# Scaling the message sums and adding x: one 64-column VectorE operation per head in place of GpSimd products and 512-column adds

### What is the reference?

```python
ex = exp(alpha_t - m[src])
denom = segment_sum(ex, src)[src]
att = ex / (denom + EPS)                # EPS = 1e-16
msg = att[:, :, None] * h_e[:, dst]
out = segment_sum(msg, src)             # N x (8 heads * 64)

x = x + gnn(layernorm(x))               # the change is in this sum
x = x + ffn(layernorm(x))               # needs mean and variance of the sum
```

### Which lines change?

GpSimd's multiplications by the reciprocals go, and the semaphore `scaled` with them. VectorE waits for its own reciprocals and then, in each block, runs one operation for each of the 8 heads: the 64 columns of the sum times the head's reciprocal (one value on each partition) plus the same 64 columns of x. The semaphore that the statistics wait for is raised by the last of the eight.

```diff
@@ gpsimd
-                pool.wait_ge(rden_ready, 1)
-                for b in range(NB):
-                    row = accs[:, b, :].rearrange("p (h d) -> p h d", h=HEADS)
-                    pool.tensor_tensor(row, row, bcast(rden[:, b, :], 2, D), ALU.mult).then_inc(scaled, 1)
@@ vector
                 dve.reciprocal(flat, flat).then_inc(rden_ready, 1)
                 dve.wait_ge(xback, 32)
+                dve.wait_ge(rden_ready, 1)
                 for b in range(NB + 1):
                     if b < NB:
-                        dve.wait_ge(scaled, b + 1)
-                        dve.tensor_tensor(x_sb[:, b, :], x_sb[:, b, :], accs[:, b, :], ALU.add).then_inc(xadd, 1)
+                        for h in range(HEADS):
+                            cols = slice(h * D, (h + 1) * D)
+                            last = dve.scalar_tensor_tensor(x_sb[:, b, cols], accs[:, b, cols], rden[:, b, h:h + 1],
+                                                            x_sb[:, b, cols], ALU.mult, ALU.add)
+                        last.then_inc(xadd, 1)
                     if b >= 1:
                         dve.wait_ge(xadd, b)
                         dve.bn_stats(st[:, b - 1, :], x_sb[:, b - 1, :]).then_inc(stats, 1)
```

More of the change, by code:

```diff
@@ L1036, in sum_messages @@
         xback, tail_clear, den_clear, den_done = sem("x_back"), sem("x_tail_clear"), sem("den_clear"), sem("den_done")
-        rden_ready, scaled, xadd, stats = sem("rden_ready"), sem("acc_scaled"), sem("x_added"), sem("stats2")
+        rden_ready, xadd, stats = sem("rden_ready"), sem("x_added"), sem("stats2")
         order, first_tile = MSG_ORDER, message_tile
```

### What does the profiler show before the change?

One profiled execution on the slowest core, in us unless ns is written; L12 is line 12 of the kernel. 1 busy time (PEld: TensorE's weight loads), 2 busy tenths in 40 slices (PEclk: granted clock), 3 DMA queues, 4 the chain that ended last, 5 costly groups with the idle time before them and its releaser, 6 DMA issues. The chain is left out here.

```text
span 1526.4 us, 25642 instructions
## 1 busy us (share of the span) xinstructions
PE 1278.7 (84%) x6689; PEld 746.8 (49%) x6764; DVE 1204.9 (79%) x2409; ACT 1013.1 (66%) x2459; POOL 871.9 (57%) x953
## 2 busy tenths in 40 slices
PE   6999939989998999998748999999998065999940
PEld 2455525555555555554424555555554044777730
DVE  8998678999998999999778999999999854122117
ACT  5555417888888898888747889898786033555510
POOL 2200017777777777777527777777775702566520
PEclk9999969999999999999959999999999576999975
DMA  8111128888888888888329877777874093433339
GB/s 232 42 63 70 58 85 231 240 246 242 248 244 249 236 251 250 254 233 245 100 92 334 254 245 233 228 226 226 252 227 138 1 327 142 134 131 133 132 119 345
DMA packets 127712, 295.35 MB, mean 193 GB/s; under 512 B 29090, under 2 KB 45206, under 8 KB 127466
## 3 DMA queue, kind: packets, MB, share of 16 engines
q0 software_dynamic: 62880, 207.55, 45.5%
q1 hardware_dynamic: 62634, 85.29, 16.8%
q10 hardware_dynamic: 2080, 1.05, 0.3%
HBM read 247.91 MB, written 45.92 MB: 192 GB/s over the span
## 5 line engine op out<-in xcount | busy, mean ns | idle before, releaser
L759 POOL DMA_INDIRECT x_sb<-table_d,target x332 | 348.5, 1050 | 106.5 <-issue 73.1
L1157 PE MATMUL m_ps<-msg,hot 128*128 128x512 f32 x672 | 370.3, 644 | 20.6 <-ACT msg L1099 20.6
L1076 POOL DMA_INDIRECT g<-he_d,target x288 | 293.4, 1019 | 119.6 <-issue 70.4
L993 ACT ACTIVATE uv<-ab,raw_a 128x512 f32<-128x512 f32 x336 | 273.7, 815 | 11.2
L918 PE MATMUL gs_ps<-room,hot_t 128*128 x944 | 261.5, 382 | 13.6 <-DVE hot_t L778 8.7
L991 ACT ACTIVATE ab<-d_ps 128x512 f32<-128x512 f32 x336 | 196.1, 584 | 89.8 <-PE d_ps L931 88.2
L785 DVE TENSOR_TENSOR x_sb<-x_sb,gs_ps 128x512 f32<-128x512 f32 x336 | 228.1, 679 | 27.3 <-DMA x_sb<-table_d,target 17.5
L789 DVE TENSOR_TENSOR uv<-uv,ab 128x512 f32<-128x512 f32 x336 | 228.9, 682 | 2.7 <-ACT uv L993 2.5
L1127 DVE TENSOR_TENSOR room<-m_ps,room 128x512 f32 x336 | 228.3, 679 | 1.4 <-PE m_ps L1157 0.4
L931 PE MATMUL d_ps<-ident,x_sb 128*128 128x128 f32 x1344 | 213.8, 282 | 10.9 <-DVE x_sb L785 9.8
L1159 PEld LDWEIGHTS den_ps<-room,hot 128*128 128x128 f32 x672 | 129.5, 193 | 164.6 <-issue 164.6
(11 more groups left out here) (299 smaller groups left out, 1740.1 us busy)
## 6 DMA issues: line engine op xcount, KB each, us to landing
early_d<-early_rows SPq DMA_DIRECT2D x48, 256.0 KB, 4.0
g<-early_d SPq DMA_DIRECT2D x12, 1024.0 KB, 7.3
x_sb<-local_d SPq DMA_DIRECT2D x84, 128.0 KB, 4.3
w_sb<-in_L_ffn_W_dram SPq DMA_DIRECT2D x16, 512.0 KB, 8.0
pair_rows<-pairs_d SPq DMA_DIRECT2D x8, 1024.0 KB, 12.8
x_sb<-table_d,target POOLq DMA_INDIRECT x336, 4.6
table_d<-row POOLq DMA_DIRECT2D x20, 260.0 KB, 2.7
he_d<-he SPq DMA_DIRECT2D x20, 256.0 KB, 2.0
```

What stands on the lines that cost most here:

```text
L759: pool.indirect_dma_start(gd[:, r, t, :], None, table_d, bass.IndirectOffsetOnAxis(ap=k["target"][:, q + t:q + t + 1], axis=0)).then_inc(g ...
L993: act.activation(uv[:, j, c, :], ab[:, j, c, :], ACT.Identity, bias=raw[:, 0, c:c + 1], scale=raw[:, 1, c:c + 1]).then_inc(ur, 1)
L1076: pool.indirect_dma_start(g[:, r, t, :, :, :].rearrange("p c h d -> p (c h d)"), None, he_d, bass.IndirectOffsetOnAxis(ap=k["target"][:, q ...
L1157: pe.matmul(m_ps[:, i % BK, :], hot[:, r, t, :], msg[:, r, t, :, :, :].rearrange("p c h d -> p (c h d)"), start=True, stop=True).then_inc( ...
```

### How fast was the old version?

| | |
|---|---|
| median of 3 runs | 1529.81 us (1527.76 to 1530.44) |
| profiled execution, its time | 1528.27 us |
| profiled execution, its span | 1526.4 us |
| busy share of TensorE, VectorE, ScalarE, GpSimd | 84%, 79%, 66%, 57% |
| end of the reciprocal of the denominators | 1180.87 us |
| end of the last statistics of the block loop | 1212.01 us |
| first aggregate of the next function | 1216.30 us |

### What was expected?

The stretch from reciprocal to last statistics, 31.1 us, was taken as wholly on the path. Eight times 0.267 plus 0.60 us made 2.73 us a block, 54.6 us for twenty, 23 us more: 1552 us, range 1539 to 1557.

### Faster or slower?

Slower: a run takes 0.6% more time than it did.

The kernel after takes 1540.4 us (median of 10 runs, 1535.63 to 1543.64) against 1529.83 us before (median of 10 runs as well): ratio 1.006, 95% interval 1.0044 to 1.0076. It is slower, as forecast, by well under 1% but clear of the noise. The medians are 10.6 us apart where 22 us were forecast: the kernel after lies at the low edge of the range, and the size is what was wrong.

What follows compares the result with a forecast made beforehand.

Steps and rivals of the forecast that it cites:

- Where it acts, and which way: Between last message sum and layer norm, wholly on the path to the end; slower, with chance 0.95.
- The fixed part of a short operation: In the block loop, each 64-column VectorE operation costs 0.20 us beyond 0.067 us for columns, paid 160 times.
- The cheap case of 0.07 us: In the block loop, a fixed part of 0.07 us gives 1.70 us a block, 34 us in all, 3 us more.
- The way to the other side: Short operations overlap, each adding under 0.11 us; block within 1.45 us, kernel near 1529 us; chance of faster 0.02.
- Nothing behind it gives any back: After the block loop, no later stage returns any of the 23 us added there.
- The old pace: In the loop before, a block's 1.45 us is GpSimd's 1.44 us product as much as VectorE's 0.85 + 0.60 us.

### Why was the prediction only half right?

**The outcome.** The kernel became slower, 1540.4 against 1529.83 us, because VectorE now issues 160 operations of 64 columns in place of 20 adds of 512, on a stretch that nothing overlaps. Each of them holds the engine for 0.196 us, of which only 0.067 us are for its columns. The block loop grew from 31.1 to 43.4 us. With the eight operations of a block merged into one of 512 columns (one head's reciprocal for all) the loop took 25.3 us and the kernel 1519.5 us; so it is the number of operations that costs, not the columns nor the multiplication. Against this, GpSimd's products no longer delay the end of the function: 3.7 us came back there, which leaves 8.5 us in the traces.

**Where it acts, and which way: right.** The prediction had the stretch behind the messages wholly on the path, since the layer norm needs all its statistics. In the traces later stages neither hide nor return the difference: from the first aggregate to the end they take 310.1 us before and 309.1 us after.

**The fixed part of a short operation: wrong, 0.20 us predicted, 0.13 us measured.** This is the step that failed. The prediction priced a short operation at 0.067 us for its 64 columns and a fixed part that doesn't depend on the width. It took 7.33 us for ten operations of 512 columns in the last stage, 0.73 us each, subtracted some 0.53 us for the columns (eight times the 0.067 us of 64) and carried 0.20 us over to the short ones. That average mixes two kinds. Rows of the timeline of VectorE in the kernel before, each of a narrow window, show the starts:

```profile
1504.76 1.53 DVE L1679 SCALAR_TENSOR_TENSOR x_sb<-pair_rows,share,x_sb 128x512 f32<-128x512 f32 x2
1505.55 1.42 DVE L1679 SCALAR_TENSOR_TENSOR x_sb<-pair_rows,share,x_sb 128x512 f32<-128x512 f32 x2
1506.21 1.53 DVE L1679 SCALAR_TENSOR_TENSOR x_sb<-pair_rows,share,x_sb 128x512 f32<-128x512 f32 x2
```

The distance is 0.79 us, then 0.66 us. In that stage the kernel makes every second operation wait for the result of the one in front of it; the others don't wait, and start 0.66 us after the one in front. Those are the ones like the eight heads of a block, which don't depend on each other: 0.66 - 0.53 = 0.13 us. The short operations of the kernel after start 0.196 us apart, which is 0.067 + 0.13. With this figure, which the kernel before already showed, the prediction's own sum would have been 8 x 0.197 + 0.60 = 2.18 us a block and 43.5 us for the loop, and it measured 43.4. The mechanism of the loop was right, and this term was 0.07 us too large, 160 times, 11 us.

**The cheap case of 0.07 us: real, but of other operations.** The prediction also named a fixed part of 0.07 us as a bound, with 34 us for the loop. With the constant 1.0 in place of the reciprocal the short operations start 0.136 us apart, a fixed part of 0.07 us, the loop took 33.7 us and the kernel 1528.88 us, the same as before within the noise. The scalar read from memory costs the other 0.06 us. The way to the other side that the prediction named, under 0.11 us for each short operation, was met in neither case.

**"Nothing behind it gives any back": wrong by 3.7 us.** The 4.3 us that VectorE waited between the loop and the next function were in the rows and were taken as constant, without a reason. They were the wait for GpSimd's drain, the instruction at the end of the function in which an engine waits for its own work to be finished: it ended at 1216.0 us, 6.9 us after the last product, while VectorE was done at 1212.0. Without the products the wait is 0.56 us. That this is the cause was shown by putting it back: one fill of 0.10 us on GpSimd after the last block made the wait 6.16 us and, side by side with the kernel after, the span 5.4 us longer (1543.52 against 1536.25 us in the medians).

**The old pace: read as shared, and it was.** The prediction set the old 1.45 us of a block down to the product of 1.44 us as much as to the add and statistics. With the products gone and the adds kept, the add shrank from 0.92 to 0.67 us, a block took 1.19 us, and the kernel 1518.44 us. VectorE had waited by semaphore for one product only, the first, 1.2 us; behind it the products cost it time by making each add longer.

Both misses point the same way: 54.6 us were predicted for the loop where 43.4 came, and 0 for the wait where -3.7 came. By the traces both are needed: the loop's miss of 11.2 us and the wait's of 3.7 us bring the 23.5 us of the sum down to the 8.5 us measured there.

The medians scatter by a few microseconds between sets of runs: they are 10.6 us apart in one and 6.6 us in the other. The intervals of the ratios, 1.0044 to 1.0076 and 1.0026 to 1.0054, are about 6.7 to 11.7 us and 4.0 to 8.3 us, so the 8.5 us explained fit the first and lie just above the second. The cause of the scatter isn't shown. In the profiled executions it isn't the loop, which took 43.39, 43.38, 43.39 and 43.39 us in the four that have the eight operations unchanged; the start of the reciprocal ahead of it moved between 1179.7 and 1182.4 us in all eight, and the time from the first aggregate to the end between 308.7 and 310.1 us.

### What carries over to other kernels?

To price many short operations, take the distance from start to start between operations that don't wait for each other, not the duration (0.274 us here) and not an average over a chain in which every second one waits (0.73 us where 0.66 us holds). Splitting an operation to give each piece its own scalar pays the fixed part for each piece: here the 160 operations cost 19.3 us over 20 plain adds, and the products and the wait that they removed were worth 7.0 and 3.7 us. When work leaves an engine, look as well at who reaches the end of the function last, and when: an engine that has finished its work may still be the one that all wait for.

### What did the runs show of the hardware that was not expected?

GpSimd's drain at the end of this function ended 6.9 us after its last operation, whether that was a gather (1170.48 to 1177.35 us), a product (1209.1 to 1216.0) or a fill of 128x1 (1224.45 to 1231.4); in the kernel with the adds alone and no products, behind a gather, it was 7.2 us (1169.1 to 1176.3). Why it takes this long wasn't tried. In the next function of the kernel before, in which GpSimd issues no transfer, its drain lasts 1.09 us and ends 0.1 us after its last operation, so it is not the same everywhere.

GpSimd and VectorE slowed each other. In the kernel before, GpSimd's first product, with VectorE idle, took 1.04 us. The second was under way when the first add started; it took 1.04 us as well, and the add 1.45 us. The eighteen products behind them, beside adds and statistics, took 1.48 to 1.49 us; the adds took 0.92 us beside them and 0.67 us without. The statistics, which read one tile only, took 0.68 us with and without the products. The Trainium skill, GPSIMD Engine Reference, section "Specifications", has GpSimd sharing its interfaces to SBUF with VectorE, with contention from VectorE's instructions that have two inputs there, as the add has; these rows agree with it.
